# A selective scan and a mixture of experts in one kernel: the jobs beside the scan are laid out anew, and the token lists are made by products

## The chip, the cores and the metric

The kernel runs on one core of a Trainium2 chip. The metric is the device time of one execution in microseconds (us), the median of several. The engines are TensorE (PE, its weight loads PEld), VectorE (DVE), ScalarE (ACT), GpSimd (POOL) and SyncE (SP, which here issues DMAs). Each takes its own instructions in order and waits for the others by semaphores.

## What is computed

Eight sequences of 512 tokens with 512 features pass a Mamba block, a LayerNorm, a mixture of experts and a second LayerNorm. Cut to what matters:

```python
xs, res = split(rmsnorm(x) @ W_in)               # 1024 channels each
xs = silu(conv4(xs) + conv_b)                    # four taps, channel by channel
dt_r, B, C = split(xs @ W_xp)                    # 128, 16 and 16 columns
delta = softplus(dt_r @ W_dt + b_dt)
h[t] = h[t-1] * exp(delta[t] * A) + delta[t] * B[t] * xs[t]   # 1024 channels x 16 states
y[t] = sum_n h[t, n] * C[t, n] + xs[t] * D
x1 = layernorm(x + (y * silu(res)) @ W_out + x)
w = top2(sigmoid(x1 @ gate.T)), normed to a sum of 2.5
out = layernorm(x1 + sum_e w_e * (silu(x1 @ w1_e) * (x1 @ w3_e)) @ w2_e
                   + (silu(x1 @ sw1) * (x1 @ sw3)) @ sw2)
```

Everything is float32. There are 8 experts with 352 hidden columns, and one shared expert of that size.

## The kernel before

**First part, `mamba`.** A sequence is scanned in `STEPS` = 32 steps. A step takes two of the eight 128-channel blocks and two of the 16 states. POOL writes `delta*u*B` for the four pairs (`inputs`, L461), two steps ahead, into one of four buffers `v`. ACT writes the four decays `exp(delta*A)` into three PSUM banks (`decay`, L661), always three scans ahead, so that each waits for the scan three places before it. DVE scans the four rows (`scan`, L957) and multiplies the even state's pair by C (`weigh`, L965), whose row ACT copies to PSUM (`copy_c`, L669). The odd state's pair is multiplied by POOL (`weigh_odd`, L469) or, in the 12 steps of `ODD_ON_DVE`, by DVE. PE adds both to y by transposing products (`sum_states`, L842): the odd pair of step k-2 first in step k, then the even pair of step k-1.

**Jobs.** What else a sequence needs is cut into jobs and written beside the scan's steps by the table `JOBS_AT`. An entry is (kind, index, distance): distance 1 is work for the next sequence, 0 for this one, -1 and -2 for those before. Kinds: `xt` (transpose the normed input), `u` (a block of `x @ W_in` with its convolution), `dt`, `bc`, `delta`, `res` (the gate branch), `fin` (y times the gate), `out` (`@ W_out`), and for the shared expert `x1t`, `h`, `v`, `down`. Each step has two halves. PE fills a job's bank (`fill`) after the odd sum (half 0) or after the even sum (half 1); two banks, 6 and 7, go round, and a fill waits until the bank's job before was taken. ACT and DVE take a half-0 job in the same step, before ACT's last decay and after DVE's last scan (`consume`). A half-1 job is taken in the next step: by ACT right after its first decay, by DVE after its first scan. A `u` job is taken by ACT (first tap, L590) and then by DVE (three taps, L917). Other work stands at fixed steps at the end of ACT's or POOL's step, by tables such as `EXP_AT`, `LN_AT`, `SKIP_AT`, `SQUARE_AT`, `SILU_U_AT` (silu of `u`, with a table load before and after).

The first, second and last sequence are written out; the third to the seventh are one loop over `b` (`sequences`). The shared expert runs here for the first six sequences: its weights come in six pieces through `w_f`, a ring of `F_RING` = 2.

**Second part, `moe`.** The last two sequences' eight tiles of 128 tokens (`KEPT`) are routed (`route`, 1.7 us each), then DVE works out for each token and choice its place `dest` in lists sorted by expert. POOL writes the token numbers there with 64 indirect DMAs of 4-byte elements to `lists_dram` (`put_tokens`, L1217), eight at a time with a wait for the eight issued 16 before; SP loads the lists back as `got`. Meanwhile PE, ACT and DVE run the shared expert on the eight kept tiles; SP loads expert n's weights right after kept tile n's rows, which wait for kept tile n-3 to be done. When all weights and the lists are there, 72 tiles of 128 list places follow (`experts`, a loop over rings of four): gather rows (L1233), transpose (L1315), 16 matmuls up (L1324), 3 transposes, 6 matmuls down (L1338), store. At the end POOL gathers two rows a token (L1251), and DVE and ACT add and norm them.

## Time and profile before

| | us |
|---|---|
| median of three runs | 3068.76 (3067.49 to 3076.77) |
| the profiled execution | 3076.46 |
| its span, first to last instruction | 3074.7 |
| first scan to last scan, eight sequences | 92.5 to 2173.6 |
| routing, until `dest` is there | 2209.0 to 2249.5 |
| lists and kept tiles, until the first expert tile | 2249.5 to 2374.8 |
| 72 expert tiles | 2374.8 to 2963.1 |
| gathering and norming the result | 2963.1 to 3074.7 |

The profile page gives busy times for the whole span: PE 2454.5 us, DVE 2009.9, ACT 1736.8, POOL 2055.8. No engine is busy all the time, and each stage has another limit, so the stages are read apart. The chain of waits that ended last passes in the list stage over POOL's indirect DMAs and their landings, and in the expert tiles over PE alone.

### The profile page before, as it was taken

How to read it: one execution, taken by the hardware profiler on the slowest of the kernel's cores; microseconds unless marked ns; L12 is line 12 of the kernel's file. 1: busy time of each engine (PE TensorE's matmuls, PEld its weight loads, DVE VectorE, ACT ScalarE, POOL GpSimd, SP SyncE). 2: the span in 40 equal slices, each digit the busy share in tenths (PEclk: the TensorE clock that was granted, in tenths of full speed). 3: DMA queues.
4: the chain of work that ended last, by engine and by line, in shares of the span. 5: the costliest groups of instructions: out<-in, count | busy, mean ns of one | idle time of the engine just before them, and what ended most of it. 6: DMA issues, size and time to landing. Idle time of an engine off the chain costs nothing. (4 is left out here: it accounts for less than half of the span.)

```text
span 3074.7 us, 36030 instructions
## 1 busy us (share of the span) xinstructions
PE 2454.5 (80%) x9730; PEld 1466.9 (48%) x9731; DVE 2009.9 (65%) x2338; ACT 1736.8 (56%) x2717; POOL 2055.8 (67%) x832
## 2 busy tenths in 40 slices
PE   6669678987987888798788879866665999999950
PEld 2445444554544455454445545545433565656530
DVE  2689988898888879788888978898530111111137
ACT  4877876786777678677767867775210221212112
POOL 0998997898789779878977987999244111111136
PEclk9789889998998999899899989976688999999975
DMA  3545455455454545445454545454277212221248
GB/s 117 161 159 164 153 166 171 158 174 162 159 163 156 177 155 175 158 159 163 154 174 156 172 161 162 148 174 161 84 183 134 63 64 66 63 67 62 68 140 318
DMA packets 201583, 447.81 MB, mean 146 GB/s; under 512 B 34272, under 2 KB 34400, under 8 KB 200104
## 3 DMA queue, kind: packets, MB, share of 16 engines
q1 hardware_dynamic: 168848, 374.23, 38.8%
q0 software_dynamic: 12960, 35.73, 3.8%
q10 hardware_dynamic: 19584, 35.66, 3.1%
q8 instruction: 75, 1.23, 0.2%
q14 instruction: 116, 0.95, 0.1%
HBM read 400.80 MB, written 44.73 MB: 145 GB/s over the span
## 5 line engine op out<-in xcount | busy, mean ns | idle before, releaser
L957 DVE TENSOR_TENSOR_SCAN v<-ps,v 128x512 f32<-128x512 f32 x1024 | 1197.8, 1206 | 155.4 <-ACT ps L661 134.8
L461 POOL TENSOR_TENSOR v<-du,b_bc 128x2048 f32<-128x2048 f32 x256 | 1160.8, 4538 | 171.3 <-PE ps L842 168.4
L661 ACT ACTIVATE ps<-delta,a_neg 128x512 f32<-128x512 f32 x1024 | 692.0, 687 | 364.6 <-DVE v L957 354.0
L842 PE MATMUL ps<-ident,v 128*128 128x128 f32 x4096 | 575.3, 291 | 118.3 <-POOL v L469 103.1
L795 PE MATMUL ps<-xn_t,w_in 128*128 128x512 f32 x1024 | 532.3, 669 | 164.0 <-DVE u L917 103.9
L842 PEld LDWEIGHTS ps<-ident,v 128*128 128x128 f32 x4096 | 512.8, 151 | 273.6 <-issue 143.8
L965 DVE TENSOR_TENSOR v<-v,ps 128x1024 f32<-128x1024 f32 x352 | 420.7, 1195 | 26.5 <-ACT ps L669 26.4
L469 POOL TENSOR_TENSOR v<-v,c_bc 128x1024 f32<-128x1024 f32 x160 | 377.2, 2357 | 80.5 <-DVE v L957 80.2
L795 PEld LDWEIGHTS ps<-xn_t,w_in 128*128 128x128 f32 x1024 | 209.4, 215 | 413.5 <-issue 318.7
L1233 POOL DMA_INDIRECT xg<-x_dram,got x72 | 68.6, 953 | 495.9 <-PE moe_ps L1315 458.7
L1324 PE MATMUL moe_ps<-w,xt 128*128 (+1 forms) x1280 | 397.9, 465 | 1.8 <-ACT xt L1408 1.5
L1324 PEld LDWEIGHTS moe_ps<-w,xt 128*128 128x128 f32 x1280 | 240.3, 193 | 123.7 <-issue 6.2
L1530 DVE TENSOR_TENSOR gated<-moe_ps,act_h 128x352 f32<-128x352 f32 x80 | 42.0, 525 | 377.0 <-ACT act_h L1414 377.0
L831 PE MATMUL ps<-w_out,sres 128*128 128x512 f32 x512 | 242.1, 619 | 22.5 <-DVE sres L931 21.6
L669 ACT ACTIVATE ps<-c_bc 128x512 f32<-128x512 f32 x352 | 209.7, 596 | 84.9 <-DVE v L965 78.1
L1414 ACT ACTIVATE act_h<-moe_ps 128x352 f32<-128x352 f32 x80 | 37.1, 464 | 389.4 <-PE moe_ps L1324 389.4
L1338 PE MATMUL moe_ps<-w,gt 128*128 (+3 forms) x480 | 227.0, 610 | 1.8 <-DVE gt L1539 1.8
L917 DVE SCALAR_TENSOR_TENSOR u<-ps,conv_w,u 128x511 f32<-128x511 f32 (+2 forms) x192 | 143.7, 748 | 117.6 <-ACT u L590 113.1
L814 PE MATMUL ps<-x_in,w_f 128*128 128x512 f32 x288 | 155.9, 692 | 49.5 <-DMA w_f<-w_f_dram 30.4
L831 PEld LDWEIGHTS ps<-w_out,sres 128*128 128x128 f32 x512 | 97.5, 199 | 127.5 <-issue 102.8
L1538 DVE COPY gt<-moe_ps 128x256 f32<-128x256 f32 x80 | 33.9, 423 | 163.7 <-PE moe_ps L1330 163.7
L1338 PEld LDWEIGHTS moe_ps<-w,gt 128*128 128x128 f32 (+1 forms) x480 | 88.4, 197 | 83.1 <-issue 81.4
(163 smaller groups left out, 2457.0 us busy)
## 6 DMA issues: line engine op xcount, KB each, us to landing
b_bc<-bc_rows_dram SPq DMA_DIRECT2D x256, 512.0 KB, 4.3
c_bc<-bc_rows_dram SPq DMA_DIRECT2D x512, 256.0 KB, 3.6
w_in<-w_in_dram SPq DMA_DIRECT2D x128, 256.0 KB, 3.1
y_rows_dram<-y ACTq DMA_DIRECT2D x72, 256.0 KB, 2.0
w<-w_dram SPq DMA_DIRECT2D x9, 1408.0 KB, 17.2
w_f<-w_f_dram SPq DMA_DIRECT2D x36, 256.0 KB, 4.1
x_in<-x_dram SPq DMA_DIRECT2D x8, 1024.0 KB, 6.8
acc<-x_dram SPq DMA_DIRECT2D x8, 1024.0 KB, 6.7
```

The lines of the kernel that those rows point to most:

```text
L461: pool.tensor_tensor(v[:, k % RING_V], du[:, GW * g:GW * (g + 1)].unsqueeze(2).to_broadcast(each), b_bc[:, k % RING_BC].unsqueeze(1).to_br ...
L469: pool.tensor_tensor(h, h, c_bc[:, k % RING_BC, 1].unsqueeze(1).to_broadcast([P, GW, L]), ALU.mult).then_inc(odd_weighed, 1)
L661: act.activation(da_ps[s % RING_DA][:], delta[:, blk], ACT.Exp, scale=a_neg[:, blk, state:state + 1]).then_inc(da_made, 1)
L669: act.activation(c_ps[:], c_bc[:, k % RING_BC, n], ACT.Copy).then_inc(c_copied, 1)
L795: last = pe.matmul(bank[:], w_in[:, n % W_RING, c], xn_t[:, c, :], start=c == 0, stop=c == KC - 1)
L814: last = pe.matmul(bank[:], w_f[:, n % F_RING, c], x1_t[:, c], start=c == 0, stop=c == KC - 1)
L831: last = pe.matmul(bank[:], sres[:, g * GB + j, tt * P:(tt + 1) * P], w_out[:, g * GB + j], start=j == 0, stop=j == GB - 1)
L842: return pe.matmul(y_ps[tt // 2][:, (tt % 2 * GW + j) * P:(tt % 2 * GW + j + 1) * P], src[:, tt * P:(tt + 1) * P], ident[:], is_transpose= ...
L957: dve.tensor_tensor_scan(h, da_ps[s % RING_DA][:], h, 0.0, ALU.mult, ALU.add).then_inc(scanned, 1)
L965: dve.tensor_tensor(h, h, c_ps[:].unsqueeze(1).to_broadcast([P, GW, L]), ALU.mult).then_inc(weighed, 1)
L1324: last_mm = pe.matmul(out[:, 0:HID], xt[:, 0, c], w13[:, e, c, lo:lo + HID], start=c == 0, stop=c == KC - 1)
L1338: last_mm = pe.matmul(y_ps[:], gt[0:hi - lo, n], w2[0:hi - lo, e, n], start=n == 0, stop=n == len(HC) - 1)
```

## The change

It does these things:

- `JOBS_AT` lets a half hold any number of jobs, and all jobs are placed anew. All `u` jobs stand in half 1 of steps 11 to 18 (before: half 1 of 12, half 0 of 13 to 19). The shared expert's `x1t` move from steps 14 to 18 to steps 10 and 11, `h` from 20, 24, 27 to 14, 15, 16, `v` from 30, 31, 31 to 24, 26, 30, and two `down` from steps 0 and 1 to 30 and 31.
- DVE takes half-1 jobs after its second scan of a step, no longer after its first. ACT's place for them is as it was.
- The fixed steps move too (input's load, square and scale earlier, exp and ln one step later); the silu of the shared expert stands with the second silu of `u` in step 19 and shares its table loads. `w_f` has three buffers. `shared_y` has one in place of two.
- The eight sequences are written out. In the last one the shared expert of the seventh runs (`LAST_AT`), so that four tiles are kept instead of eight.
- The lists are made on chip. For each of eight parts of four tiles DVE writes one-hot rows of a token's row in its tile and of its tile times the token number, and PE sums their products in one bank; DVE copies it to `got`. `lists_dram`, the 64 writes and SP's loads are gone.
- There are 71 expert tiles, not 72, all written out. The first 12 of the 32 result tiles' rows are loaded while the expert tiles run.

```diff
-W_TILES, W_RING, F_RING = 2 * DI // P, 2, 2
+W_TILES, W_RING, F_RING = 2 * DI // P, 2, 3
...
-    12: (("xt", 3, 1), ("u", 0, 1)),
-    13: (("u", 1, 1), ("fin", 1, 0)),
...
-    16: (("u", 4, 1), ("x1t", 2, -1)),
-    17: (("u", 5, 1), ("fin", 2, 0)),
+    12: ((("fin", 0, 0),), (("u", 1, 1),)),
+    13: ((("fin", 1, 0),), (("u", 2, 1),)),
...
+    16: ((("h", 2, -1),), (("u", 5, 1),)),
+    17: ((("fin", 2, 0),), (("u", 6, 1),)),
...
-LOAD_X_AT, SQUARE_AT, X_ROOT_AT, SCALE_AT = 5, 6, 7, 8
-SILU_U_AT = {16: 0, 20: 1}
+LOAD_X_AT, SQUARE_AT, X_ROOT_AT, SCALE_AT = 1, 3, 4, 6
+SILU_U_AT = {16: 0, 19: 1}
...
-EXP_AT = {4: (2, 0), 11: (3, 0), 24: (0, 1), 30: (1, 1)}
-LN_AT = {5: (2, 0), 12: (3, 0), 25: (0, 1), 31: (1, 1)}
+EXP_AT = {5: (2, 0), 12: (3, 0), 22: (0, 1), 30: (1, 1)}
+LN_AT = {6: (2, 0), 13: (3, 0), 23: (0, 1), 31: (1, 1)}
...
-SILU_H_AT = 28
-LOAD_F_AT = {14: (0, 1), 22: (2,), 26: (3,), 29: (4,), 31: (5,)}
+SILU_H_AT = 19
+LOAD_F_AT = {8: (0, 1, 2), 15: (3,), 16: (4,), 17: (5,)}
...
-MOE_TILES = -(-(TOPK * NTOK // P + E - 1) // RING) * RING
+MOE_TILES = TOPK * NTOK // P + E - 1
...
-KEPT, KEPT_RING = 2 * TT, 3
+KEPT, KEPT_RING = TT, 3
...
                         if k - 1 in ODD_ON_DVE:
                             weigh(b, k - 1, 1)
+                    elif not first:
+                        weigh(b - 1, STEPS - 1, 1)
+                    scan(b, k, 1)
+                    if k > 0:
                         consume(b, jobs_at(k - 1, 1, past, last))
                     elif not first:
-                        weigh(b - 1, STEPS - 1, 1)
                         consume(b - 1, jobs_at(STEPS - 1, 1, past - 1, False))
-                    scan(b, k, 1)
...
+            def list_tokens(m):
+
+                pe.wait_ge(tile_hot_made, m + 1)
+                for c in range(TOPK):
+                    for i in range(LIST_PART):
+                        first, last = m == c == i == 0, m == LIST_PARTS - 1 and c == TOPK - 1 and i == LIST_PART - 1
+                        add = pe.matmul(list_ps[:, 0:MOE_TILES], row_hot[:, m % 2, c, i], tile_hot[m % 2][:, c, i], start=first, stop=last)
+                add.then_inc(listed, 1)
...
             for g in range(KEPT):
+                for m in range(LIST_PACE * g, min(LIST_PACE * (g + 1), LIST_PARTS)):
+                    tiles_of(m)
                 gate_u(g, g == 0)
                 if g > 0:
                     add_kept(g - 1)
                 copy_g(g, g == 0)
+                if LIST_PACE * g < LIST_PARTS <= LIST_PACE * (g + 1):
+                    dve.wait_ge(listed, LIST_PARTS)
+                    dve.tensor_copy(got[:], list_ps[:, 0:MOE_TILES]).then_inc(list_made, 1)
+            owners()
             add_kept(KEPT - 1)
```

ACT's instructions from the end of step 16 of the second sequence into step 17, before (`L661` decays, `L669` C row, `L677` y, `L527` and `L531` silu of `u` and of the gate, `L617` an `x1t` job, `L590` the first tap of a `u` job):

```order
L590 ACTIVATE u<-ps,conv_b,conv_w 128x512
L661 ACTIVATE ps<-delta,a_neg 128x512
L677 ACTIVATE y_t<-ps 128x512 x2
L527 ACT_TABLE_LOAD
L527 ACTIVATE u<-u 128x2048
L531 ACTIVATE sres<-sres 128x2048
L759 ACT_TABLE_LOAD
L661 ACTIVATE ps<-delta,a_neg 128x512
L617 ACTIVATE x_in<-ps 128x4x128
L661 ACTIVATE ps<-delta,a_neg 128x512 x2
L669 ACTIVATE ps<-c_bc 128x512
L590 ACTIVATE u<-ps,conv_b,conv_w 128x512
```

The same place now (lines are one further down):

```order
L662 ACTIVATE ps<-delta,a_neg 128x512
L678 ACTIVATE y_t<-ps 128x512 x2
L528 ACT_TABLE_LOAD
L528 ACTIVATE u<-u 128x2048
L532 ACTIVATE sres<-sres 128x2048
L760 ACT_TABLE_LOAD
L662 ACTIVATE ps<-delta,a_neg 128x512
L591 ACTIVATE u<-ps,conv_b,conv_w 128x512
L662 ACTIVATE ps<-delta,a_neg 128x512 x2
L670 ACTIVATE ps<-c_bc 128x512
```

The tap that stood three decays and a C row behind the silus now stands one decay behind them, and the tap ahead of them is gone from the step's end. DVE at the same place, before (`L957` scans, `L917` a `u` job's three taps, `L931` a `fin` job):

```order
L957 SCALAR_TENSOR_TENSOR v<-ps,v 128x512
L917 SCALAR_TENSOR_TENSOR u<-ps,conv_w,u 128x511
L917 SCALAR_TENSOR_TENSOR u<-ps,conv_w,u 128x510
L917 SCALAR_TENSOR_TENSOR u<-ps,conv_w,u 128x509
L957 SCALAR_TENSOR_TENSOR v<-ps,v 128x512 x3
L965 TENSOR_TENSOR v<-v,ps 128x2x512
L957 SCALAR_TENSOR_TENSOR v<-ps,v 128x512
L917 SCALAR_TENSOR_TENSOR u<-ps,conv_w,u 128x511
```

and now:

```order
L957 SCALAR_TENSOR_TENSOR v<-ps,v 128x512 x3
L917 SCALAR_TENSOR_TENSOR u<-ps,conv_w,u 128x511
L917 SCALAR_TENSOR_TENSOR u<-ps,conv_w,u 128x510
L917 SCALAR_TENSOR_TENSOR u<-ps,conv_w,u 128x509
L957 SCALAR_TENSOR_TENSOR v<-ps,v 128x512
L965 TENSOR_TENSOR v<-v,ps 128x2x512
L957 SCALAR_TENSOR_TENSOR v<-ps,v 128x512
L931 TENSOR_TENSOR sres<-ps,sres 128x512
```

Before, the taps of the block filled in step 16 ended step 16 and those of step 17 came after its fourth scan; now the one set of taps of step 17 stands after its second scan (the first of the three scans ends step 16).

DVE behind `dest` before (the owners of the tiles, then kept tile 0):

```order
L1518 CAST dest<-dest_f 128x64
L1521 TENSOR_SCALAR past<-slot,ends 128x72 x8
L1522 TENSOR_REDUCE owner<-past 128x72
L1523 TENSOR_SCALAR owner<-owner 128x72
L1524 CAST expert<-owner 128x72
L1530 TENSOR_TENSOR gated<-moe_ps,act_h 128x352
```

and now (three such parts stand ahead of kept tile 0, three ahead of tile 1, two ahead of tile 2; the owners come after the last):

```order
L1492 CAST dest<-dest_f 128x64
L1494 TENSOR_SCALAR list_row_i<-dest 128x64
L1495 TENSOR_SCALAR list_tile_i<-dest 128x64
L1496 CAST list_row<-list_row_i 128x64
L1497 CAST list_tile<-list_tile_i 128x64
L1507 TENSOR_TENSOR yg<-list_row,row 128x1024
L1509 TENSOR_TENSOR past<-list_tile,slot 128x568
L1512 TENSOR_TENSOR past<-past,token_f 128x568
L1507 TENSOR_TENSOR yg<-list_row,row 128x1024
```

24 operations for the lists stand on DVE ahead of the third kept tile's end, and POOL's 64 writes are gone.

## Rows read from the trace of the kernel before

**Rows 1.** Windows by stage, the columns in the first row; sequences 1, 2, 3-7, 8.
```profile
core 0: us, PE busy (x) PEld busy (x) DVE busy (x) ACT busy (x) POOL busy (x), PEclk, DMA share, GB/s
92.50:335.70 243.20, 187.24 (x792) 113.47 (x792) 216.63 (x205) 183.53 (x287) 223.49 (x69) 0.88 0.52 169
335.70:595.60 259.90, 209.94 (x888) 127.96 (x888) 225.89 (x224) 196.36 (x305) 232.44 (x75) 0.92 0.51 165
595.60:1940.30 1344.70, 1128.42 (x4680) 663.27 (x4680) 1132.98 (x1116) 995.67 (x1541) 1152.29 (x367) 0.92 0.50 163
1940.30:2173.60 233.30, 163.48 (x736) 116.93 (x736) 206.17 (x197) 152.68 (x226) 215.22 (x68) 0.75 0.46 153
2209.00:2249.50 40.50, 29.03 (x154) 19.78 (x154) 25.01 (x157) 10.99 (x22) 3.61 (x15) 0.70 0.77 294
2249.50:2374.80 125.30, 71.29 (x208) 39.96 (x209) 17.34 (x43) 7.24 (x14) 67.60 (x83) 0.82 0.77 120
2374.80:2963.10 588.30, 585.07 (x2088) 350.70 (x2088) 82.29 (x216) 116.19 (x216) 65.71 (x69) 1.00 0.21 65
2963.10:3074.70 111.60, 0.00 (x0) 0.00 (x0) 75.59 (x144) 26.02 (x33) 75.22 (x72) 0.52 0.83 294
```

**Rows 2.** Windows: the fourth sequence's steps 0-11, 12-19, 20-31.
```profile
864.40:961.80 97.40, 83.02 (x361) 51.52 (x362) 85.61 (x85) 76.08 (x126) 87.61 (x32) 0.89 0.49 164
961.80:1044.40 82.60, 59.11 (x236) 34.54 (x235) 66.12 (x69) 53.10 (x81) 67.86 (x21) 0.86 0.48 162
1044.40:1133.90 89.50, 84.37 (x342) 46.43 (x340) 75.08 (x72) 70.09 (x103) 74.97 (x23) 1.00 0.49 163
```

**Rows 3.** Timeline, turn of the loop: start, length, instruction, idle time before, releaser.
```profile
1133.90 1.22 DVE L957 TENSOR_TENSOR_SCAN v<-ps,v 128x512 f32<-128x512 f32 x1 [2.48 <-issue]
1135.80 6.19 PE L814 MATMUL ps<-x_in,w_f 128*128 128x512 f32 x8 [5.01 <-DMA w_f<-w_f_dram]
1142.02 0.69 DVE L927 TENSOR_TENSOR gated_t<-ps,gated_t 96x512 f32<-96x512 f32 x1 [5.79 <-PE ps L814]
```

**Rows 4.** Timeline, step 13 of the fourth sequence: the first `u` job.
```profile
968.38 6.28 PE L795 MATMUL ps<-xn_t,w_in 128*128 128x512 f32 x8 [5.21 <-ACT xn_t L581]
975.37 3.60 PE L795 MATMUL ps<-xn_t,w_in 128*128 128x512 f32 x8
974.83 0.78 ACT L590 ACTIVATE u<-ps,conv_b,conv_w 128x512 f32<-128x512 f32 x1 [2.78 <-PE ps L795]
975.64 2.32 DVE L917 SCALAR_TENSOR_TENSOR u<-ps,conv_w,u 128x511 f32<-128x511 f32 x3 [8.36 <-ACT u L590]
```

**Rows 5.** Timeline, end of step 16: the last scan and ACT around the silus.
```profile
1009.53 1.21 DVE L957 TENSOR_TENSOR_SCAN v<-ps,v 128x512 f32<-128x512 f32 x1
1010.85 0.68 ACT L661 ACTIVATE ps<-delta,a_neg 128x512 f32<-128x512 f32 x1
1018.87 0.69 ACT L661 ACTIVATE ps<-delta,a_neg 128x512 f32<-128x512 f32 x1
```

**Rows 6.** Groups by form, fourth sequence: count, busy us, mean ns, idle before.
```profile
L542 ACT ACTIVATE du<-soft_e 128x1024 f32<-128x1024 f32 x4 | 4.2, 1059 | 0.1
```

**Rows 7.** The page's groups of instructions, whole run.
```profile
L965 DVE TENSOR_TENSOR v<-v,ps 128x1024 f32<-128x1024 f32 x352 | 420.7, 1195 | 26.5 <-ACT ps L669 26.4
L795 PE MATMUL ps<-xn_t,w_in 128*128 128x512 f32 x1024 | 532.3, 669 | 164.0 <-DVE u L917 103.9
```

**Rows 8.** Timeline: a routed tile, the last list write, the first expert tile.
```profile
2228.62 0.17 DVE L1482 COPY scores<-moe_ps 128x8 f32<-128x8 f32 x1 [1.06 <-PE moe_ps L1277]
2352.22 0.97 POOL L1217 DMA_INDIRECT lists_dram<-put,put_at  x1 [0.31 <-issue]
2374.83 1.09 PE L1315 MATMUL moe_ps<-identity,xg 128*128 128x128 f32 x4 [6.15 <-DMA xg<-x_dram,got]
```

**Rows 9.** Windows: DMA rate without and with list writes.
```profile
2230.00:2250.00 20.00, 13.15 (x52) 8.23 (x50) 15.57 (x69) 4.31 (x8) 0.36 (x2) 0.74 0.98 405
2280.00:2290.00 10.00, 0.83 (x3) 0.19 (x1) 0.53 (x1) 0.46 (x1) 5.11 (x8) 0.72 1.10 111
```

365 lines of the change are left out of this document (178 added, 187 removed), and 6 rows, old and new, of the table JOBS_AT.

## The prediction

> **What bounds the kernel now.** I read the windows by stage first [rows 1]. In the expert tiles PE is busy 585.1 of 588.3 us at full clock: that stage is PE's alone, 588.3/72 = 8.17 us a tile. In the list stage no engine is busy for much more than half of 125.3 us. In the scan no engine is full either: of the 1344.7 us of the third to seventh sequence (268.9 each) POOL is busy 230.5 a sequence, DVE 226.6, PE 225.7. So a sequence could be some 38 us shorter before POOL's work alone set it, and what it loses is waits. Next I split one sequence in three [rows 2]. In steps 20 to 31 PE is busy 84.4 of 89.5 us at full clock: it sets that third. In steps 12 to 19 (the `u` jobs) nobody is near full; DVE has 66.1 of 82.6. In steps 0 to 11 DVE has 85.6 and POOL 87.6 of 97.4. Last I read the timeline for the largest waits in it.
>
> **The scan, part by part.** The work itself hardly changes: the same jobs, the same scans. What changes is where DVE and PE wait.
>
> Steps 0 to 11. At the turn from one sequence to the next DVE waits 5.79 us for the last `v` product, since PE waits 5.01 us for the sixth piece of `w_f`, whose load waits for a free buffer; and 2.48 us before the first scan, where nothing but the loop's turn stands [rows 3]. With three buffers and `v` in steps 24, 26 and 30, loaded by step 17, the first goes; written out, the second goes. At most 8.3 us; late next is the gate's silu at the end of step 0, which stays. Against this the square of the input (four rows) joins a step with other ACT work, and the scale joins the two ln operations: ACT holds back a decay where its block is longer than about 3.1 us, as DVE has four scans and a product (some 4.5 us less the 0.7 and 0.7 of two decays) before it needs it. I take 1.5 for both. But POOL's 87.6 us are near: 97.4 - 8.3 + 1.5 = 90.6, and POOL with its `du` work at these steps cannot go under 88. I take 89.5; that is -8.
>
> Steps 20 to 31. Of PE's jobs three `h`, `dt_begin` and one `out` leave this third and two `down` come. A fill of eight matmuls takes 3.60 us warm [rows 4], so five fills of 3.45 (3.60 less the overlap) leave, two of 3.0 (six matmuls) come: 84.4 - 17.2 + 6.0 = 73.2. The bound passes to POOL's 75.0 [rows 2] plus what it moves here, `lack`, `delta` and `du` of the next sequence being all in 24 to 27 and one C product more: about 80 to 82. The separate table loads for the silu of `h` (two, and the silu) leave step 28; they come back in step 19, merged. I take 83: -6.5.
>
> Steps 12 to 19. The first `u` job costs most now: PE waits 5.21 us for ACT's copies of the normed input, then fills cold in 6.28 us (3.60 is the warm price of the same eight), and DVE waits 8.36 us [rows 4]. Now all `xt` are done in step 10, one step ahead of the fill. I take 2.5 left, of the bounds 0.5 (warm) and 4.5 (cold): -5.9. But the `u` jobs now stand where ACT's block from the step before hits them. ACT's last decay of a step waits for DVE's last scan of it, which ends at 1010.74; decay, y, two silus and two table loads follow, and the next decay starts at 1018.87 [rows 5]. With the decay's 0.69 and the tap's 0.78 a tap there ends 9.6 us after that scan. Before, DVE had four scans and a product to do first. Now it has two scans (2.3 us), so it waits 7.2 us in step 17; before it lost 3.5 there in two waits of the timeline. That is +3.7. Likewise in steps 13 and 14: behind the three exp operations, 1.06 each [rows 6], the tap ends about 0.7 + 3.2 + 0.7 + 0.8 = 5.4 after the last scan, where DVE is there after 2.3 and a `fin` of 0.6: +2.4; behind ln and `su` (some 3.4) as much: +2.5. Step 19's merged silus hold back one decay by about 2.9 instead of 1.5. Sum -5.9 + 3.7 + 2.4 + 2.5 - 1.3 (a `u` step that no longer waits for PE, as PE's fill now has most of a step) = +1.4: about 84. PE gets 11.5 us more work here, 59.1 before [rows 2], with 82.6 to do it in: not the bound, if its clock is granted.
>
> Together 89.5 + 83 + 84 = 256.5 against 269.5 in the sequence read, -13 or so; as POOL's lead of two steps takes up part of one step's wait I take -14 for each of five: -70. The second sequence (259.9) has no such wait for `w_f`: only PE's part, -5. The first (243.2) has neither and gets the later taps: +2. The last gains its `v` wait at the start, and gets the seventh's shared expert in steps with room (PE 163.5 of 233.3 [rows 1]): -5. The scan: **-78**, with bounds of -30 (the ends of the estimates against me: every tap wait, cold fills) and -180 (all waits gone, below).
>
> **Routing, lists and kept tiles.** Four routed tiles fewer: each takes some 1.7 us (0.64 of work on DVE and 1.06 of waiting for PE [rows 8]), but four more of the others come at about 0.3: 4 x (1.7 - 0.3) = 5.6 less, `dest` is there at 2243.9 on the old time scale. Then POOL's 64 writes go, which end at 2353.2 and let the first expert tile start at 2374.8 [rows 8]. In their place DVE writes eight parts: a product of 128x1024 is 1.20 us [rows 7], one of 568 by its share 0.7, so 1.2 + 0.7 + 0.7 = 2.6 and 21 for all. PE's product of 71 columns is not in the trace; from the fill's matmuls, 3.60/8 = 0.45 for 512 columns, and as each product is two such passes, it is between 0.13 and 0.9; near the lower end for 71 columns, 0.25 to 0.45, so 2 to 3.6 us a part, beside DVE. Followed in order: parts 0 to 2 until 2253, kept tile 0, parts 3 to 5 until 2268, kept tile 0's sum at 2275, parts 6 and 7 until 2281, list at 2290, owners and tile 3's sum at 2303, and the gather into the first slot waits for that sum. With its issue and landing the first expert tile starts at about 2307. Weights: SP's last five pairs (5 x 2.23 MB, by their shapes) wait for tile 0's sum at 2275. At 405 GB/s, which the stage had without list writes, where it had 111 with them [rows 9], they need 27 us: until 2303. Both arrive together: 2374.8 - 2307.5 = **-67** (bounds -50, with cold PE and slower loads, and -76).
>
> The Trainium skill, page DMA: Bandwidth & Descriptors, section Where 436 GB/s comes from, says that loads from HBM are held to about 358 GB/s a core. The trace shows 405 for such loads, so I use that; by the page's figure they would need 31 us, an estimate, and the sum would be 4 us less good.
>
> **Expert tiles.** One fewer: **-8**. Written out or in a loop, PE has only 588.3 - 585.1 = 3.2 us of idle time in all of it [rows 1], so the loop's turns cost at most that. The Trainium skill, page Runtime: NRT & Kernel Launch, section Instruction fetch mechanics, holds that a taken branch breaks the sequential prefetch. At the price of DVE's 2.48 a turn and 17 turns that rule would give 42 us here; PE's row allows 3.2.
>
> **The end.** 64 gathers go one by one through POOL, busy 75.2 of 111.6 us [rows 1], and stay. 12 of 32 row loads leave the crowded stretch. I take **-1** (0 to -6).
>
> Sum: -78 - 67 - 8 - 1 = -154. The profiled execution took 3076.5, so 2922.5; the median of the runs is 7.7 lower, 3068.8 - 154 = **2915**.
>
> **The rivals.** (A) POOL's pace. If the waits behind ACT's blocks are swallowed by the two steps' lead, each sequence runs at POOL's busy time plus some 9 us, as the last one does without its 8 us `v` wait (233.3 - 215.2 - 8 = 10): 240 for the five, 232 for the first, 241 for the second, -8 for the last. That is -145 - 11 - 18 - 8 = -182, and 2811. For it: POOL and DVE hardly wait in the last sequence. Against: its steps carry no taps and few silus. (B) The scan gains nothing: PE fills the `u` steps with 59.1 + 11.5 us at the clock of 0.86 that it has there [rows 2], and cold fills (6.28 for 3.60 [rows 4]) hold the taps of `u` by 2 us in each of seven steps, 14 a sequence, which is the whole gain: 2993. For it: PE waited before cold fills there; against: fewer gaps now. (C) The weights: at half of 405 GB/s they come 27 us later, 2940. For it: gathers and stores share the engines; against: both are small then. (D) Slower than before: the 71 written-out tiles need instructions faster than they are fetched. It decides from (154 + 9)/71 = 2.3 us a tile, a tile of 10.5 us. Against: the second sequence is written out and its steps are as long as the loop's where the jobs are the same, with 888 matmuls in 259.9 us. The change also may not do all it says, for instance if the lists are late; that lies within (C).
>
> **How the numbers follow.** Chances: forecast 0.60, (A) 0.14, (B) 0.12, (C) 0.11, (D) 0.03. The range takes the scan's likely bounds and the list stage's, most of the way to (A) and (B): 2835 to 2980. The bounds of 0.3% are 9 us, about what a measurement of this kernel can tell. All cases but (D) are faster by more: faster 0.96, same 0.01, slower 0.03.
>
> **What would show it.** In the profile after, windows of the third to seventh sequence of about 255 us each (A: 240, B: 269). DVE with a wait of about 7 us for ACT's tap in step 17 and of 2 to 3 in steps 13 and 14; none for `v` at the turn; PE below 80 of its steps 20 to 31. No waits of POOL on list writes, the first expert tile some 98 us after the end of the first part's work (2209 to 2307; before 166), its start set by the gather or the weights within a few us of one another. Expert tiles of 8.1 us. I would be wrong if POOL, not DVE, waits least in the `u` steps, if PE's clock there is near 0.7, or if PE starves in the written-out tiles.

## The result, and the profile after

The changed kernel takes 2985.9 us (median of 4 runs, 2984.0 to 2990.8) beside 3068.1 of the kernel before (3066.9 to 3076.8) in the same comparison: ratio 0.9721, 95% interval 0.9708 to 0.9734. It is faster by 82 us, where 153 were forecast (2915, range 2835 to 2980), and the result lies outside the range. The profiled executions have spans of 3074.7 and 2985.2 us, a difference of 89.5.

First the windows by stage of the changed kernel, with the columns of [rows 1] in the first row: sequences 1, 2, 3 to 7 and 8, routing, lists with the kept tiles, expert tiles, end.

```profile
core 0: us, PE busy (x) PEld busy (x) DVE busy (x) ACT busy (x) POOL busy (x), PEclk, DMA share, GB/s
90.50:339.90 249.40, 186.46 (x792) 111.91 (x792) 216.80 (x206) 184.51 (x288) 227.71 (x69) 0.88 0.52 168
339.90:602.50 262.60, 214.22 (x902) 127.39 (x903) 226.26 (x225) 194.96 (x303) 232.45 (x75) 0.92 0.50 165
602.50:1923.50 1321.00, 1101.49 (x4682) 651.62 (x4681) 1132.07 (x1116) 982.59 (x1530) 1153.19 (x366) 0.93 0.51 166
1923.50:2153.20 229.70, 176.03 (x828) 117.56 (x826) 207.44 (x199) 162.91 (x241) 214.28 (x67) 0.89 0.50 164
2193.60:2226.00 32.40, 21.13 (x102) 14.34 (x102) 25.29 (x158) 6.15 (x12) 0.00 (x0) 0.68 0.79 318
2226.00:2292.60 66.60, 50.31 (x224) 37.33 (x224) 30.42 (x52) 3.18 (x6) 4.03 (x4) 0.80 0.51 209
2292.60:2872.40 579.80, 577.21 (x2058) 346.08 (x2059) 81.14 (x213) 115.21 (x212) 63.29 (x67) 0.99 0.21 69
2872.40:2985.20 112.80, 0.76 (x2) 0.00 (x0) 75.72 (x144) 26.61 (x33) 74.80 (x72) 0.52 0.77 263
```

Read beside [rows 1] they place the whole gain. From the start of the first scan to the start of the last one (the first start of these windows and the end of the fourth) the kernel before has 2081.1 us and this one 2062.7: the scan gained 18.4 (78 forecast). From there to the first expert tile it was 201.2 us (2173.6 to 2374.8) and is 139.4 (2153.2 to 2292.6): 61.8 gained (67 forecast). The expert tiles gained 8.5 (8), the end lost 1.2 (1 gained forecast), and the first scan starts 2.0 earlier. 18.4 + 61.8 + 8.5 - 1.2 + 2.0 = 89.5. So 60 of the missing 65 us of spans are missing in the scan.

The fourth sequence's steps 0 to 11, 12 to 19 and 20 to 31 (windows):

```profile
866.75:965.89 99.14, 77.01 (x356) 49.42 (x354) 81.66 (x81) 80.63 (x140) 88.24 (x32) 0.90 0.51 165
965.89:1051.33 85.44, 67.56 (x259) 37.84 (x260) 68.02 (x72) 51.52 (x73) 64.21 (x20) 0.92 0.50 160
1051.33:1132.98 81.65, 76.58 (x325) 43.61 (x324) 76.79 (x74) 64.41 (x95) 78.26 (x24) 0.98 0.51 169
```

The forecast was 89.5, 84 and 83. But it was worked out from the windows in [rows 2], and the inner bounds of those, 961.8 and 1044.4, lie 3 us behind the first scans of steps 12 and 20. The windows above are cut at the first scans. Cut in the same way, the same sequence before is:

```profile
864.36:958.70 94.34, 81.34 (x350) 50.24 (x351) 82.55 (x83) 73.05 (x122) 84.55 (x31) 0.90 0.49 164
958.70:1041.70 83.00, 58.25 (x244) 34.65 (x242) 66.52 (x70) 55.48 (x85) 68.26 (x22) 0.87 0.48 160
1041.70:1133.90 92.20, 86.91 (x344) 47.60 (x344) 77.78 (x75) 70.78 (x104) 77.67 (x23) 0.98 0.50 165
```

So steps 0 to 11 of this sequence became 4.8 us longer where 8 less was forecast, steps 12 to 19 became 2.4 longer (1.4 forecast), and steps 20 to 31 became 10.6 shorter (6.5 forecast). In the first stretch DVE has no more work than before (81.7 against 82.6), so it waits more. What it waits for stands in the timeline of those steps (start, length, engine, line, what was idle before it and for whom). Steps 4 and 5 first, then 8 to 10, then 26 and 27:

```profile
911.22 2.08 PE L803 MATMUL ps<-dt_r,w_dt 128*128 128x512 f32 x2 [3.72 <-ACT delta L610]
914.79 4.81 PE L831 MATMUL ps<-w_out,sres 128*128 128x512 f32 x8
919.64 0.69 DVE L941 TENSOR_TENSOR acc<-ps,acc 128x512 f32<-128x512 f32 x1 [3.24 <-PE ps L831]
...
941.98 1.12 PE L803 MATMUL ps<-dt_r,w_dt 128*128 128x512 f32 x2 [2.61 <-ACT sres L614]
946.86 5.92 PE L795 MATMUL ps<-xn_t,w_in 128*128 128x512 f32 x8 [3.75 <-ACT delta L610]
952.81 0.60 ACT L614 ACTIVATE sres<-ps 128x512 f32<-128x512 f32 x1 [3.15 <-PE ps L795]
954.02 1.22 DVE L957 TENSOR_TENSOR_SCAN v<-ps,v 128x512 f32<-128x512 f32 x1 [3.12 <-ACT ps L662]
...
1098.59 5.15 PE L814 MATMUL ps<-x_in,w_f 128*128 128x512 f32 x8 [3.66 <-DVE sres L931]
1103.77 0.69 DVE L927 TENSOR_TENSOR gated_t<-ps,gated_t 128x512 f32<-128x512 f32 x1 [2.40 <-PE ps L814]
```

All jobs' fills take turns in two PSUM banks. Step 8 now holds three fills one behind the other: `res` 6, `delta` 6, `delta` 7. The third needs the bank of the first, which ACT has not yet copied (2.61 us); the next step's `res` 7 needs the bank of `delta` 6, which ACT takes only among the decays of step 9 (3.75). PE has stood idle in both waits, and fills cold, that is at the lower of its two clocks: 5.92 us for eight matmuls that take 3.60 at the higher one (warm) [rows 4]. ACT then waits 3.15 us for that fill, the next decay stands behind its copy, and DVE waits 3.12 for that decay. One full bank has become a wait on all three engines. (Three loads of `w_f` stand in step 8 too. They are not the cause: e5 below keeps them there, and step 10 falls from 9.8 to 6.4 us all the same.) Steps 4 and 26 show the same with `delta` 4, `out` 6, `delta` 5 and with two `fin` ahead of a `v` product. The clock granted to PE in those microseconds (windows): 

```profile
940.00:943.00 3.00, 1.02 (x2) 0.30 (x2) 3.00 (x4) 2.67 (x6) 2.06 (x1) 1.00 0.84 241
946.90:950.00 3.10, 3.10 (x4) 1.46 (x5) 3.10 (x4) 2.77 (x5) 3.10 (x2) 0.50 1.01 377
```

PEclk is 1.00 (2.4 GHz) at step 8's fills and 0.50 (1.2 GHz) after the wait.

The `u` steps went nearly as forecast. Their waits of DVE, steps 12, 13, 14, 17 and 20 (before in [rows 4, 5]):

```profile
970.92 2.32 DVE L917 SCALAR_TENSOR_TENSOR u<-ps,conv_w,u 128x511 f32<-128x511 f32 x3 [2.71 <-ACT u L591]
981.80 2.31 DVE L917 SCALAR_TENSOR_TENSOR u<-ps,conv_w,u 128x511 f32<-128x511 f32 x3 [2.37 <-ACT u L591]
992.82 2.31 DVE L917 SCALAR_TENSOR_TENSOR u<-ps,conv_w,u 128x511 f32<-128x511 f32 x3 [2.50 <-ACT u L591]
1027.31 2.31 DVE L917 SCALAR_TENSOR_TENSOR u<-ps,conv_w,u 128x511 f32<-128x511 f32 x3 [7.89 <-ACT u L591]
1058.29 4.57 DVE L957 TENSOR_TENSOR_SCAN v<-ps,v 128x512 f32<-128x512 f32 x4 [2.40 <-ACT ps L662]
```

And the start of the expert tiles (before in [rows 8]): a part of the list by products, at the slower and at the faster clock, SP's issue of the first of the last five pairs of weights, the first gather, the first expert tile.

```profile
2231.64 3.62 PE L1318 MATMUL moe_ps<-tile_hot,yg 128*128 128x71 f32 x16
...
2245.72 1.90 PE L1318 MATMUL moe_ps<-tile_hot,yg 128*128 128x71 f32 x16
...
2258.19 0.43 SPq L1146 DMA_DIRECT2D w<-w_dram  x1
...
2282.96 1.19 POOL L1205 DMA_INDIRECT xg<-x_dram,got  x1 [89.75 <-DVE y L1543]
...
2292.62 1.11 PE L1285 MATMUL moe_ps<-identity,xg 128*128 128x128 f32 x4 [12.15 <-DMA w<-w_dram]
```

The window in which those weights come (the last number is the DMA rate in GB/s):

```profile
2258.00:2292.60 34.60, 21.49 (x90) 13.31 (x89) 13.06 (x29) 1.52 (x3) 4.03 (x4) 0.85 0.98 402
```

The weights, not the gather, come last: 34 us after they were asked for, at 402 GB/s. 5 x 2.23 MB alone would need 28 at that rate; the rest of the bytes in the window (stores, gathers, the last kept tile's load) share it.

### The profile page after: what moved, and what is told of

Same layout as the page of the kernel before. It is cut to its first block and busy times, and to the rows that moved or that the text cites. A ratio compares the mean times of both kernels' runs of the same rounds, so it can differ in the third digit from the quotient of the medians.

```text
span 2985.2 us, 31042 instructions
## 1 busy us (share of the span) xinstructions
PE 2409.1 (81%) x9769; PEld 1441.7 (48%) x9769; DVE 2023.4 (68%) x2349; ACT 1725.5 (58%) x2702; POOL 1990.2 (67%) x750
## 5 line engine op out<-in xcount | busy, mean ns | idle before, releaser
L957 DVE TENSOR_TENSOR_SCAN v<-ps,v 128x512 f32<-128x512 f32 x1024 | 1198.1, 1206 | 128.6 <-ACT ps L662 125.3
L795 PE MATMUL ps<-xn_t,w_in 128*128 128x512 f32 x1024 | 524.4, 661 | 180.6 <-DVE u L917 116.3
L842 PEld LDWEIGHTS ps<-ident,v 128*128 128x128 f32 x4096 | 489.9, 146 | 205.0 <-issue 136.2
L842 PE MATMUL ps<-ident,v 128*128 128x128 f32 x4096 | 541.0, 282 | 52.6 <-POOL v L470 44.8
L1294 PE MATMUL moe_ps<-w,xt 128*128 (+1 forms) x1200 | 373.3, 465 | 1.8 <-ACT xt L1383 1.5
L1294 PEld LDWEIGHTS moe_ps<-w,xt 128*128 128x128 f32 x1200 | 225.0, 193 | 117.0 <-issue 6.2
L917 DVE SCALAR_TENSOR_TENSOR u<-ps,conv_w,u 128x511 f32<-128x511 f32 (+2 forms) x192 | 143.7, 749 | 150.7 <-ACT u L591 146.1
L1308 PE MATMUL moe_ps<-w,gt 128*128 (+3 forms) x450 | 206.8, 595 | 1.8 <-DVE gt L1536 1.8
L814 PE MATMUL ps<-x_in,w_f 128*128 128x512 f32 x336 | 164.1, 634 | 22.0 <-DVE sres L931 22.0
L831 PEld LDWEIGHTS ps<-w_out,sres 128*128 128x128 f32 x512 | 96.5, 199 | 116.8 <-issue 98.4
L1414 ACT ACTIVATE y<-moe_ps 128x512 f32<-128x512 f32 x71 | 42.4, 597 | 142.2 <-PE moe_ps L1308 142.2
## 6 DMA issues: line engine op xcount, KB each, us to landing
c_bc<-bc_rows_dram SPq DMA_DIRECT2D x512, 256.0 KB, 3.7
w_in<-w_in_dram SPq DMA_DIRECT2D x128, 256.0 KB, 2.9
y_rows_dram<-y ACTq DMA_DIRECT2D x71, 256.0 KB, 2.0
w_f<-w_f_dram SPq DMA_DIRECT2D x42, 256.0 KB, 6.1
```

Of the source, the lines that this page charges most:

```text
L795: last = pe.matmul(bank[:], w_in[:, n % W_RING, c], xn_t[:, c, :], start=c == 0, stop=c == KC - 1)
L814: last = pe.matmul(bank[:], w_f[:, n % F_RING, c], x1_t[:, c], start=c == 0, stop=c == KC - 1)
L831: last = pe.matmul(bank[:], sres[:, g * GB + j, tt * P:(tt + 1) * P], w_out[:, g * GB + j], start=j == 0, stop=j == GB - 1)
L842: return pe.matmul(y_ps[tt // 2][:, (tt % 2 * GW + j) * P:(tt % 2 * GW + j + 1) * P], src[:, tt * P:(tt + 1) * P], ident[:], is_transpose= ...
L957: dve.tensor_tensor_scan(h, da_ps[s % RING_DA][:], h, 0.0, ALU.mult, ALU.add).then_inc(scanned, 1)
L1294: last_mm = pe.matmul(out[:, 0:HID], xt[:, 0, c], w13[:, e, c, lo:lo + HID], start=c == 0, stop=c == KC - 1)
```

## The experiments

Five comparisons were made on several chips. The kernel before had medians of 3068.1, 3084.2, 3083.9, 3070.5 and 3078.3 us in them, the changed kernel 2985.9 in both of its own. So ratios are to the kernel before of the same comparison. Smaller differences are read from times beside 2985.9 and from the spans inside the traces. They are firmest between runs of one comparison: c_after, e5, e6 and e7 are of one; g1, g2 and g3 of another; h1 and h2 of another; e1 to e4 of another. The table has those: from the start of the first scan to the start of the last, and the mean of the five sequences 3 to 7, whole and by steps, worked out from the starts of the first scan of each step (before: 2081.2; 268.9; 94.3, 83.0, 91.7).

| run | median us | ratio to before, 95% | scans, us | a sequence | 0-11 | 12-19 | 20-31 |
|---|---|---|---|---|---|---|---|
| changed, first comparison | 2985.9 | 0.9721 (0.9708-0.9734) | 2062.7 | 264.2 | 96.6 | 85.6 | 82.0 |
| c_after | 2985.9 | 0.9678 (0.9662-0.9695) | 2062.8 | 264.2 | 96.5 | 85.5 | 82.2 |
| e4_before_unrolled | 3066.2 | 0.9947 (0.9930-0.9964) | 2060.5 | 264.8 | 94.4 | 81.6 | 88.9 |
| e1_two_y | 2996.5 | 0.9722 (0.9702-0.9742) | 2077.0 | 266.2 | 97.2 | 85.9 | 83.1 |
| e2_weights_first | 2978.5 | 0.9660 (0.9639-0.9682) | 2065.0 | 264.9 | 97.2 | 85.5 | 82.2 |
| e3_fills_apart | 2977.1 | 0.9659 (0.9637-0.9682) | 2053.8 | 262.7 | 90.7 | 90.2 | 81.9 |
| e5_deltas_early | 2937.4 | 0.9522 (0.9507-0.9538) | 2015.2 | 256.7 | 91.0 | 86.1 | 79.6 |
| e6_one_silu | 2997.1 | 0.9717 (0.9701-0.9733) | 2073.4 | 266.2 | 97.1 | 79.0 | 90.1 |
| e7_all | 2939.0 | 0.9524 (0.9509-0.9540) | 2032.3 | 259.7 | 92.7 | 79.2 | 87.8 |
| g1_early_kept | 2924.1 | 0.9524 (0.9502-0.9546) | 2012.7 | 256.0 | 90.3 | 86.0 | 79.6 |
| g2_silu_late_ln | 2938.5 | 0.9567 (0.9546-0.9589) | 2031.5 | 259.4 | 91.8 | 79.0 | 88.6 |
| g3_short_blocks | 2909.5 | 0.9470 (0.9448-0.9493) | 2002.6 | 254.7 | 90.8 | 84.4 | 79.6 |
| h1_su_early | 2920.8 | 0.9481 (0.9462-0.9499) | 2013.2 | 256.7 | 91.0 | 86.1 | 79.6 |
| h2_fins_apart | 2917.7 | 0.9474 (0.9456-0.9492) | 2007.8 | 256.0 | 89.3 | 87.0 | 79.6 |

The step lengths behind it, means of sequences 3 to 7, steps 0 to 31 from left to right:

```
before  13.8 9.8 8.0 8.1 6.9 7.0 8.0 5.9 6.7 8.3 5.6 6.2 | 7.4 18.9 9.7 9.3 9.3 11.5 8.8 8.2 | 6.2 7.2 6.7 7.8 9.1 7.8 9.7 6.2 6.7 9.4 6.2 8.8
changed  8.8 9.9 8.6 8.0 7.2 9.4 7.0 7.1 6.7 6.8 9.8 7.2 | 11.2 10.9 10.4 9.3 9.3 16.4 9.2 8.9 | 8.1 5.6 5.6 6.9 7.3 6.3 7.9 9.0 6.7 6.7 6.2 5.6
e5       8.5 10.0 8.2 8.0 7.2 6.9 7.0 8.1 6.7 6.8 6.4 7.2 | 11.2 10.9 10.4 9.3 9.3 16.4 9.6 8.9 | 8.1 5.6 5.6 6.9 7.3 6.3 7.9 6.2 6.7 6.7 6.6 5.6
g3       8.5 10.1 8.6 8.0 7.2 6.9 7.0 6.1 7.4 7.0 6.4 7.6 | 13.1 9.8 8.4 9.3 9.3 16.4 9.1 8.9 | 8.1 5.6 5.6 6.9 7.3 6.3 7.9 6.2 6.7 6.7 6.6 5.6
```

**One part alone: the kernel before, written out.**

```
-            body(0, 0, False)
-            body(1, 1, False)
-            with eng.Fori(2, NB - 1) as b:
-                body(b, 2, False)
-            body(NB - 1, 2, True)
+            for b in range(NB):
+                body(b, min(b, 2), b == NB - 1)
```

> The kernel before with nothing changed but that the mamba part's sequences are written out. Theory A (the 2.48 us before the first scan of a looped sequence are the loop's turn and lie on the path): five times 2.5 less, 3055 to 3058 by the median of before, 3068. Theory B (late next at the turn is the v product for which DVE waits 5.8 us anyway, or POOL): no change, 3064 to 3070. If fetching a longer program costs time: slower, above 3075.

A looped sequence went from 268.9 to 264.8 us, 4.1 less, more than the 2.5 of the wait at the turn alone. By steps, 2.0 of it are in step 31, where that wait stood (8.8 to 6.8), none in steps 0 and 1 (23.6 together both times), 1.4 in steps 12 to 19 and 0.8 in steps 20 to 30. Why steps far from the turn became shorter stays open. The 4.1 are the difference of two traces; the medians of this comparison, 3084.2 and 3066.2, give by the ratio's interval 11 to 22 us, or 2 to 4 for each of the five (theory A: 10 to 13 in all). The whole scan took 2060.5 us, no more than in the changed kernel. So the changed kernel's 18.4 us in the scan are no more than what writing out gives by itself; the relaid jobs gave nothing on top (264.2 us a sequence against 264.8). And what was freed at the turn went in part into the wait behind it, as theory B said. DVE's wait for the last `v` product is 8.27 us here, 5.79 in [rows 3]:

```profile
1128.58 6.10 PE L811 MATMUL ps<-x_in,w_f 128*128 128x512 f32 x8 [5.00 <-DMA w_f<-w_f_dram]
1134.72 0.69 DVE L924 TENSOR_TENSOR gated_t<-ps,gated_t 96x512 f32<-96x512 f32 x1 [8.27 <-PE ps L811]
```

The Trainium skill, page Runtime: NRT & Kernel Launch, section Instruction fetch mechanics, holds that a taken branch breaks the sequential prefetch and stalls when its target lies outside the part then held. The scan agrees in sign, with 4.1 us a turn, though no run shows how much of that is fetching; the expert tiles, looped before and written out now, took 8.17 us each both times (588.3/72, 579.8/71), as the weighing ahead of the result had bounded it.

**The crowded steps, undone twice.** First with the fills spread as far as they would go:

```
     2: ((("out", 4, -1),), (("delta", 4, 0),)),
     3: ((("out", 5, -1),), (("delta", 5, 0),)),
     4: ((("out", 6, -1),), ()),
     ...
     8: ((("res", 6, 0),), (("delta", 6, 0),)),
     9: ((("res", 7, 0),), (("delta", 7, 0),)),
    10: ((("xt", 0, 1), ("xt", 1, 1)), (("xt", 2, 1), ("xt", 3, 1))),
    11: ((("x1t", 0, -1), ("x1t", 1, -1)), (("u", 0, 1),)),
    12: ((("fin", 0, 0), ("x1t", 2, -1)), (("u", 1, 1),)),
    13: ((("fin", 1, 0), ("x1t", 3, -1)), (("u", 2, 1),)),
```

> The changed kernel with the crowded steps thinned out: delta 4 and 5 in steps 2 and 3 (not both in 4), delta 7 in step 9 (not 8), the xt jobs in step 10 and the x1t jobs in 11, 12 and 13. Theory A (two banks for three fills in one step: PE stands behind ACT, then fills cold, ACT stands behind PE, DVE waits 3.2 us in step 5 and 3.1 + 1.2 + 1.5 in steps 9 to 11): 4 to 8 us for each of seven sequences, 2930 to 2957. Theory B (POOL's pace sets these steps, or the waits move on to the u steps): 2980 to 2990.

2977.1, 9 us gained: neither theory's range. By steps both are seen: 0 to 11 fell from 96.6 to 90.7 (step 5 from 9.4 to 6.9, step 10 from 9.8 to 5.6), 12 to 19 rose from 85.6 to 90.2, in steps 12 to 14, where an `x1t` now stands between `fin` and `u`, so that `u` needs the bank that DVE has yet to empty of `fin`. The timeline of steps 12 and 13:

```profile
1227.54 5.53 PE L795 MATMUL ps<-xn_t,w_in 128*128 128x512 f32 x8 [1.91 <-DVE sres L931]
...
1240.25 5.40 PE L795 MATMUL ps<-xn_t,w_in 128*128 128x512 f32 x8 [2.43 <-DVE sres L931]
```

The crowd had been moved, not dissolved. So the second time the `x1t` stayed and the deltas went earlier, and the second `v` product away from the two `fin`:

```
     7: ((("res", 5, 0),), (("delta", 6, 0),)),
     8: ((("res", 6, 0),), (("delta", 7, 0),)),
    ...
    26: ((("fin", 4, 0), ("fin", 5, 0)), ()),
    27: ((("v", 1, -1),), (("res", 1, 1),)),
```

(steps 2 to 4 as above; 9 to 13 as in the changed kernel)

> The changed kernel with no step that holds three fills of which two wait for one another, and the x1t jobs left where they are: delta 4 to 7 in steps 2, 3, 7 and 8, and the second v product in step 27 instead of behind two fin in step 26. Theory A (crowded steps: in the run with the fills apart steps 5, 10 and 11 lost 8 us, and 4.6 came back only because x1t jobs stood between fin and u in steps 12 and 13): DVE's 3.2 in step 5, most of 3.1 in step 9 and 2.4 in step 27 go and nothing comes back, 6 to 8 us a sequence, 256 to 259 us for a looped one, 45 to 55 in all. Theory B (POOL's pace, some 88 us for steps 0 to 11): at most 3 us a sequence, 20 in all, and POOL's waits go down by as much.

> The changed kernel itself, unchanged, as the measure for the other runs of this chip: a ratio to the kernel before of 0.972, as in its own comparison (0.9708 to 0.9734), and a span from first to last scan within 2 us of 2062.7. Anything else would say how much the chip adds to a comparison across calls.

First c_after, the changed kernel once more. It took the same time and its scans 2062.8 us, within the 2 us forecast, but its ratio is 0.9678 where 0.972 was expected, since the kernel before took 3083.9 in this comparison and 3068.1 in the first.

Then e5: 2937.4 beside those 2985.9, on the same chip: 48.5 us for moving four fills to other steps (`delta` 4, 5 and 6 and one `v`; `res` 1 also goes to the other half of step 27), with no work taken away. Theory A said 45 to 55. Steps 5, 10 and 27 went from 9.4, 9.8 and 9.0 to 6.9, 6.4 and 6.2; step 7 gave 1 back. The second `delta` no longer waits, nor does PE go cold (the same stretch of e5, from `delta` 6 to `res` 7; fills of 3.70):

```profile
1169.14 1.02 PE L803 MATMUL ps<-dt_r,w_dt 128*128 128x512 f32 x2
...
1171.87 3.70 PE L795 MATMUL ps<-xn_t,w_in 128*128 128x512 f32 x8 [0.83 <-ACT sres L614]
...
1177.15 1.02 PE L803 MATMUL ps<-dt_r,w_dt 128*128 128x512 f32 x2
1178.39 3.70 PE L795 MATMUL ps<-xn_t,w_in 128*128 128x512 f32 x8 [0.22 <-ACT sres L614]
```

POOL is busy 230.5 us of a sequence of 256.7 (before 230.5 of 268.9); its pace did not hold the gain back. In steps 20 to 31 alone it is near: 77.7 of 79.6 us busy, DVE 76.8.

**The single buffer for the shared expert's result.** ACT waits 1.05 and 1.53 us for its store in steps 0 and 1 of the fourth sequence. A second buffer only fits with two `w_f` buffers in place of three:

```
-        shared_y = sb("shared_y", [P, DM])
+        shared_y = sb("shared_y", [P, 2, DM])
...
-W_TILES, W_RING, F_RING = 2 * DI // P, 2, 3
+W_TILES, W_RING, F_RING = 2 * DI // P, 2, 2
```

> The changed kernel with two buffers for the shared expert's result again, paid for with two w_f buffers in place of three (its loads spread to steps 8, 15, 16, 17 and 25, in the last sequence 21). Theory A (the scan's missing gain is lost to ACT's and PE's waits in steps 0 to 11): ACT no longer waits 1.05 and 1.53 us for the store, DVE's 1.9 us before L965 in step 0 and its 1.5 us for fin in step 1 go, so 2 to 3.4 us for each of six or seven sequences: 2962 to 2974. Theory B (POOL's pace sets steps 0 to 11 and swallows what is freed there): 2983 to 2989. If three w_f buffers were needed, slower: above 2990.

The loads of `w_f` move with it (steps 8, 15, 16, 17 and 25). 2996.5, 10.6 more than the changed kernel and above both theories' ranges, where the expectation put the case that three `w_f` buffers are needed. The waits for the store went (steps 0 and 1: 18.7 to 17.8 us), and the sequence became 2.0 longer. DVE's wait in step 27 rose from 2.40 to 3.78 us, behind a `v` fill that took 6.53 us where it took 5.15: the load of its `w_f` piece was there, PE had waited for the `fin` as before, and filled cold for longer.

```profile
1098.90 6.53 PE L815 MATMUL ps<-x_in,w_f 128*128 128x512 f32 x8 [3.66 <-DVE sres L932]
1105.47 0.69 DVE L928 TENSOR_TENSOR gated_t<-ps,gated_t 128x512 f32<-128x512 f32 x1 [3.78 <-PE ps L815]
```

The same fill takes either length in the changed kernel too: step 27 has 8.7 us in some of its sequences and 10.0 in others (10.3 in c_after). So the wait for the store is not what the first steps cost: DVE still waits 1.29 and 2.53 us in them. The two buffers were not tried apart, so what made this run slower is not shown.

**What starts the expert tiles.**

```
+            order = [("x", 0), ("w", 0), ("x", 1), ("w", 1), ("x", 2)] + [("w", n) for n in range(2, E)] + [("x", 3)]
```

> The changed kernel, but SP issues the last kept tile's load behind all weights, not ahead of five of the eight pairs, so the weights no longer stand behind the wait for the first kept tile. Theory A (the weights set the first expert tile, PE's wait of 12.15 us there): they are there by about 2255, the gather sets the start at about 2286 in place of 2292.6: 2978 to 2981. Theory B (the gather and its list set it anyway, the weights only came last by chance): 2984 to 2988. If the last kept tile comes too late behind 11 MB, slower, up to 2995.

The loop below then issues the loads in this order. 2978.5 (7.4 less). The first expert tile starts 134.1 us after the last scan's start instead of 139.4, and now waits for the gather:

```profile
2288.48 1.09 PE L1286 MATMUL moe_ps<-identity,xg 128*128 128x128 f32 x4 [6.70 <-DMA xg<-x_dram,got]
```

Theory A. The gather in turn waits for the sum of the last kept tile, in whose buffer it lands.

> The changed kernel with the deltas early (steps 2, 3, 7, 8; the second v product in step 27) and four buffers for the four kept tiles. Theory A (the two are independent, both on the path): 48.5 less than the changed kernel for the deltas, as measured, and 12 for the kept tiles (first expert tile 127 us after the last first scan, 139.4 in the changed kernel): 2925. Theory B (the kept tiles' 12 us come back in the expert tiles or the end, for instance since the weights and the early rows now share the engines at other times): 2933 to 2938.

With `KEPT, KEPT_RING = TT, 4` on top of the early deltas, both waits go (2103.5 to 2230.7 is 127.2 us):

```profile
2220.22 1.19 POOL L1205 DMA_INDIRECT xg<-x_dram,got  x1 [77.86 <-DVE got L1554]
2230.69 0.63 PE L1285 MATMUL moe_ps<-identity,xg 128*128 128x128 f32 x4 [1.07 <-issue]
```

2924.1, 13 less than with the deltas alone, 12 forecast. The two ran on different chips and their ratios are the same (0.9524 and 0.9522), so the gain rests on the traces: from the last scan to the first expert tile it is 138.1 us in e5 and 127.2 here. PE now goes from the last kept tile to the first expert tile.

**One block of silus instead of two.** Step 17's wait of 7.89 us is the largest left.

```
-SILU_U_AT = {16: 0, 19: 1}
-SILU_RES_AT = {0: 0, 16: 1}
+SILU_U_AT = {19: (0, 1)}
+SILU_RES_AT = {0: 0, 19: 1}
```

with `dt`, `bc`, two deltas and what hangs on them one step later.

> The changed kernel with the two silus of step 16 (u and the gate) put into step 19's block, and what needs them (dt, bc, two deltas, exp to du, the store of B and C) one step later; two table loads of 1.28 us fewer a sequence. Theory A (a block of ACT costs DVE its length less what DVE has to do before it needs the next decay: 2.3 us ahead of a tap, some 4 otherwise): DVE's 7.9 us in step 17 go to below 1, its 2.4 in step 20 grow to some 6.2, 3.5 a looped sequence, 25 in all. Theory B (the products that need the silus come late, PE or POOL is the bound of steps 20 to 31): 0, or up to 10 slower.

> As the run with the deltas early and four kept buffers, and the silus of step 16 in step 19's block, but with the first ln of the next sequence in step 25, not 24, where ACT copies y. The one silu block alone made the kernel 11 us slower: steps 17 and 20 together gained 2.3 us a sequence, and steps 23 to 25 gave back 4. Theory A (the ln in the y step made those 4): steps 23 to 25 come back to 20.5 us (24.5 there), so 2 to 3 us a sequence are gained: 2905 to 2912. Theory B (dt, bc and the deltas packed into 20 to 23 behind the silus give it back wherever ln stands): 2920 to 2940.

e6 is 11 us slower than the changed kernel, g2 14 slower than g1. Step 17 fell from 16.4 to 9.9 us and step 20 rose from 8.1 to 12.3, 2.3 gained; steps 22 to 25 gave back 4 in e6 and 5 in g2 (there 6.6, 7.8, 9.2, 7.6 against 5.6, 6.9, 7.3, 6.3), so ln in step 24 was not the reason. Theory B. In g2's timeline (start, length, waits):

```profile
1292.95 1.22 DVE L958 TENSOR_TENSOR_SCAN v<-ps,v 128x512 f32<-128x512 f32 x1 [6.00 <-ACT ps L662]
1294.81 6.33 PE L801 MATMUL ps<-u,w_xp 128*32 128x512 f32 x8 [4.27 <-DVE acc L939]
1305.63 0.60 ACT L596 ACTIVATE dt_r<-ps 128x512 f32<-128x512 f32 x1 [3.42 <-PE ps L801]
1310.05 0.59 ACT L600 ACTIVATE small_rows<-ps 32x512 f32<-32x512 f32 x1 [2.12 <-PE ps L801]
1311.25 1.22 DVE L958 TENSOR_TENSOR_SCAN v<-ps,v 128x512 f32<-128x512 f32 x1 [2.07 <-ACT ps L662]
```

While ACT runs the long block (9.6 us) DVE waits for a decay and PE, after one fill, for DVE. It stands idle 4.27 us and fills cold in 6.33 (the same form takes 3.62 in the next step), and then ACT waits for PE and DVE for ACT. The wait goes on behind the block.

> Deltas early and one silu block as in the two runs beside it, the gate's first silu in step 2 instead of step 0, where ACT also copies y, and four kept tiles in four buffers, so that no load of weights and no gather waits for a kept tile's sum. Theory A (all of these waits are on the path and independent): 45 + 25 + 7 in the scan and, in the first expert tile's start, 5 from the weights and 4 from the gather: ratio to the changed kernel 0.970, 255 us or less for a looped sequence. Theory B (POOL's pace: 230 us busy a sequence and 9 of waits it can't shed is 240; the nearer to it the less each edit gives): the edits add up to at most half of that, 0.985. For the four kept tiles alone theory A says 129 to 131 us from the last first scan to the first expert tile (139.4 in the changed kernel, 134.1 with the weights first).

e7 joins the deltas, this block, the gate's first silu in step 2 and the kept buffers: 2939.0, 2 more than e5 beside it, which has the deltas alone. Against g1, which has neither silu edit, it is 15 slower: 259.7 a sequence against 256.0. Moving the silu of the gate made steps 1 to 3 no shorter (9.9, 8.6, 9.3 against 9.7, 8.0, 8.0). The ratio to the changed kernel is 0.984, theory B's figure, but not for its reason: POOL is busy 230.7 of the 259.7 us and waits for the rest, and steps 5, 10 and 27 are as short as in e5 (6.9, 6.4, 6.2). It loses its time in steps 20 to 25, behind the silu block, and in steps 2 and 3.

**The length of ACT's blocks.**

```
-LOAD_X_AT, SQUARE_AT, X_ROOT_AT, SCALE_AT = 1, 3, 4, 6
+LOAD_X_AT, SQUARE_AT, X_ROOT_AT, SCALE_AT = 1, 3, 4, 7
...
-EXP_AT = {5: (2, 0), 12: (3, 0), 22: (0, 1), 30: (1, 1)}
-LN_AT = {6: (2, 0), 13: (3, 0), 23: (0, 1), 31: (1, 1)}
+EXP_AT = {5: (2, 0), 11: (3, 0), 22: (0, 1), 30: (1, 1)}
+LN_AT = {6: (2, 0), 12: (3, 0), 23: (0, 1), 31: (1, 1)}
...
-LAYERNORM_AT = {7: (0, 1), 9: (2, 3)}
+LAYERNORM_AT = {9: (0, 1), 10: (2, 3)}
```

> As the run with the deltas early and four kept buffers, with ACT's blocks shortened where DVE waits behind them: exp and ln of the last group in steps 11 and 12 instead of 12 and 13, so that the first hides behind the first u product, for which ACT waits anyway, and ln no longer shares step 13 with su; the scale of the input in step 7, the normed rows in 9 and 10. Theory A (DVE's wait in a u step is ACT's block less some 1 us, in another step less some 4): DVE's 2.37 in step 13 to 1.3, 2.5 in step 14 to 1.5, 2.3 in step 7 away, 3 to 4 us a sequence: 2897 to 2906. Theory B (what is freed there is lost again since POOL, 230 of 256 us busy, sets the pace): 2918 to 2928, with POOL's waits on PE and DVE down by what DVE no longer waits.

2909.5, 14.6 less than g1: the fastest kernel of this study, 76 us below the changed one and 0.9470 of the one before, though in neither theory's range. Steps 7, 13 and 14 fell by 1.7, 1.1 and 2.0 us, and step 12 rose by 1.9. The exp hides behind the first `u` product only in part: DVE's wait there is 4.81 us where it was 2.71 in g1, 2.1 of the 3.2 that the three exp operations take.

```profile
1197.90 2.32 DVE L917 SCALAR_TENSOR_TENSOR u<-ps,conv_w,u 128x511 f32<-128x511 f32 x3 [4.81 <-ACT u L591]
1207.70 2.31 DVE L917 SCALAR_TENSOR_TENSOR u<-ps,conv_w,u 128x511 f32<-128x511 f32 x3 [1.28 <-ACT u L591]
```

Two of the five sequences took 252.7 and 253.5 us, so POOL, busy 230.5 a sequence, sets no floor at 254 to 256.

```
-SKIP_AT = {3: (1, 0), 13: (2, 0), 17: (3, 0), 26: (0, 1)}
+SKIP_AT = {3: (1, 0), 10: (2, 0), 17: (3, 0), 26: (0, 1)}
```

> As the run with deltas early and four kept buffers (2924, 0.9524 of before), with the scale in step 7, the normed rows in 9 and 10, and su of the third group in step 10 instead of 13; exp and ln of the last group back in steps 12 and 13. In the run with the short blocks exp in step 11 did not hide behind the first u product but made step 12 2 us longer; step 14 became 2 shorter, step 7 1.5 to 2. Theory A (DVE waits for ACT's block less what it has to do before it needs the decay): step 12 back to 11.2, step 13 at 10.9, step 14 at 8.4 to 8.8, step 11 at most 0.5 longer for the block of 2.8 in step 10: a looped sequence of 252 to 253.5 us, ratio 0.944 to 0.947. Theory B (POOL's pace, busy 230): 254 to 256 whatever the blocks, ratio 0.948 to 0.952.

With the su in step 10 (exp and ln back in 12 and 13, the scale and the normed rows as in g3) it is 2920.8 and 256.7 a sequence, where theory A had 252 to 253.5 and theory B 254 to 256. Step 14 fell (9.2), but step 11 rose to 8.6 and step 12 to 12.4. PE waits 2.79 us there for ACT's copies of `x1t`, so the first `u` is filled late and ACT's tap waits for it:

```profile
1196.01 1.15 PE L807 MATMUL ps<-ident,acc 128*128 128x128 f32 x8 [2.79 <-ACT x_in L618]
1202.46 0.78 ACT L591 ACTIVATE u<-ps,conv_b,conv_w 128x512 f32<-128x512 f32 x1 [2.11 <-PE ps L795]
```

In steps 9 to 11 PE and with it DVE wait for ACT's copies (sixteen for `xt`, four for `x1t`): steps 11 and 12 together took 2.6 us more than in g1, about what the su takes (four operations of 0.7), though two of the normed rows stand in step 10 too and were not tried apart. The rule of the expectation, that only what exceeds DVE's own work costs, did not hold where others wait for ACT's copies.

```
     0: ((("down", 2, -2),), ()),
     1: ((("fin", 6, -1),), (("down", 3, -2),)),
     2: ((("fin", 7, -1),), (("delta", 4, 0),)),
     3: ((("out", 4, -1),), (("delta", 5, 0),)),
     4: ((("out", 5, -1),), ()),
     5: ((("out", 6, -1),), (("out", 7, -1),)),
```

> As the run with su early, with the two fin of the turn in steps 1 and 2 instead of both in 1, the last down between them, delta 4 and 5 still in 2 and 3, out 4 to 7 in steps 3, 4 and 5 (two), the input's load and square one step later. Theory A (the turn holds the last crowded step: PE waits 4.3 us there for ACT's copy of the last down, which stands behind the silu block, and the second fin comes late): steps 0 to 2 go from 8.4 + 9.4 + 8.0 to some 24, 1 to 2 us a sequence, though 5 or 6 may get 1 longer: ratio 0.003 to 0.005 below the run beside it. Theory B (step 1 is the silu block's 2.53 us, which no fill can cure): no change, or up to 1 us a sequence slower for the two out in step 5.

The input's load and square also stand one step later. Steps 0 to 2 went from 26.6 to 24.6 us, as theory A said, step 6 rose by 1.4 behind the two `out`, and the kernel was 3 us faster than h1 (2917.7; ratio lower by 0.0007 where 0.003 to 0.005 was expected, within the intervals). So the turn seems to be a crowded step too: 2 us less in it, 0.7 a sequence (256.7 to 256.0) with what came back elsewhere. That edit together with g3's blocks was not tried.

## Why the prediction was wrong

**The step that failed** is the term for steps 0 to 11: 97.4 - 8.3 + 1.5 = 90.6, taken as 89.5, or 8 less than before. The mean of the five sequences became 2.3 longer instead (94.3 to 96.6). The term counted what ACT's blocks add and what the two waits at the turn give back. It put at nothing what the relaid table does to the two banks: three fills in a step, of which the third needs a bank that ACT or DVE empties late. Steps 5, 10 and 27 (the last of another term) became longer by 2.4, 4.2 and 2.8 us than before; e5 takes 2.5, 3.4 and 2.8 of that back. With these fills moved apart (e5) the scans took 2015.2 us, 66.0 less than before, where 78 were forecast. So an edit that moves four fills and takes no work away accounts for 47.5 of the missing 60 us. The link by link account, from a full bank through PE's idle time and slower clock to DVE's wait, is read from the timelines; no run gave the jobs a third bank, so the shares of the wait and of the clock are not told apart.

Three readings beneath that term were wrong as well. It starts from 97.4 us, but by the first scans the sequence read had 94.3 there. The 2.48 us of the turn stand ahead of a sequence's first scan, so they were never in these steps but in step 31, which fell from 8.8 to 5.6; step 0 gave back 5.0 (13.8 to 8.8) of the 5.8 named for it. For the sum of a sequence neither matters, as the next third had what this one lacked. And the floor of 88 for POOL came from the same bounds: in e5 POOL is busy 85.0 us of steps 0 to 11, which take 91.0. With the right bounds the forecast's own terms give 94.3 - 5.8 + 1.5 = 90.0, which e5 comes near. The 1.5 for ACT's blocks was about right, if the 1.2 and 1.0 us by which steps 7 and 11 became longer are those blocks and copies; g3, which moves them out of step 7, takes 1.7 back there.

**The other steps of the scan.** Steps 12 to 19: +1.4 forecast, +2.6 measured on the mean of the five; the waits by name were 2.5, 2.4, 2.5 and 7.2 forecast, 2.71, 2.37, 2.50 and 7.89 measured. (The 1.4 us more that the forecast names behind step 19's silus are missing from its sum; they fall in step 20, where DVE waits 2.40.) Steps 20 to 31: -6.5 forecast, -9.7 measured; the 2.48 of the turn belongs here. PE is busy 76.6 us in them for 73.2 forecast; that count leaves out the last `v` fill, still in the next sequence in [rows 3] and now in step 30. The second sequence, -5 forecast, became 2.7 longer: the same crowded steps, as with e5 it takes 254.6 instead of 262.6, 5.2 less than before. The first, +2 forecast, became 6.2 longer, and e5 takes only 1.7 of that back (247.6); the rest, most of it in its steps 0 to 11, stays open. The last: -5 forecast, -3.6 measured.

**Writing out**, 2.5 us a looped sequence by the row of DVE's wait, is worth 4.1 between two traces, 2 to 4 by the medians.

**Routing, lists and kept tiles**: -67 forecast, -61.8 measured. The gather's chain was right to 0.2 us: 2307.5 - 2173.6 = 133.9 forecast, 134.1 in e2, where it alone sets the start. The term for the weights was short. The forecast asks for them 101.4 us after the last scan and gives them 27 us, the weights alone at 405 GB/s. They were asked for after 105.0 us and took 34 at 402 GB/s, with 2.8 MB of other traffic among them (34.6 x 402 = 13.9 MB, of which 11.1 are weights). The price of a part of the list on PE, 2 to 3.6 us, was measured as 1.90 warm and 3.62 cold. The Trainium skill, page DMA: Bandwidth & Descriptors, section Where 436 GB/s comes from, holds loads from HBM to 358 GB/s a core. The trace again shows more, 402 for all traffic of the window, as the 405 was for its own.

**Expert tiles and end**: -8 and -1 forecast, -8.5 and +1.2 measured.

**The rivals.** (B) gave a time of 2993, near the result, but not by its mechanism: the `u` steps cost 1.2 us more than forecast, at a clock of 0.92, where (B) had 14 for them. One of their fills took 6.03 us, after 5.00 of idle time on PE, but was done before ACT came to its tap. PE's clock did fall, behind full banks, in the steps around 5, 10 and 27. (C), late weights, is true at a fifth of its price: 5.3 us, by e2. (A), POOL's pace, set nothing over a whole sequence at 252.7 us or above; what it would do nearer 240 no run shows. (D) did not occur: 8.17 us a tile in both kernels.

What stays open: why the kernel before differs by 16 us between comparisons and the changed one did not in its two, why some sequences of one execution differ by 3 us from their neighbours (252.7 and 255.9 in g3), and steps 0 and 1, where DVE still waits 1.3 and 2.5 us around the silu block in every version that has it in step 0.

## What to carry to other kernels

When a table of jobs is laid anew, follow the buffers that the jobs pass through, not only the engines: for each fill ask which earlier job holds its bank and in which step that one's consumer gets to it. Two fills that need one another's bank in one step cost a wait on the producer, a cold producer, a wait on the consumer and a wait on whoever shares its queue. And try the parts apart: here writing out alone gave as much in the scan as the whole relaid schedule.

## What was not expected

A wait of 3.7 us on PE costs it more than 3.7 us. The eight matmuls behind it took 5.92 us instead of 3.60, with a granted clock of 0.50 in the first 3.1 us. Behind the silu block it was 6.33 instead of 3.62 after a wait of 4.27. A single block of ACT of some 10 us was worse than two of 7 and 6 (by 11 us in e6, 14 in g2), though it saves two table loads of 1.28 us; the slow fill behind it is the part of that which the timeline shows. And the kernel whose sequences are looped took from 3068 to 3084 us in five comparisons, 3083.9 and 3078.3 of them on one chip, while the changed kernel took 2985.9 on two chips.
